# Order of VectorE's work in the second layer: maxima, a low half and the finish

**Trace summary.** How to read it: one execution, slowest core, us unless ns; L and a number is a source line. 1 busy time by engine, 2 the same in 40 slices (tenths; PEclk the granted TensorE clock), 3 DMA queues, 4 the chain that set the end, 5 groups by cost and what they waited for, 6 DMA issues and landing times.

```text
span 1007.5 us, 38534 instructions
## 1 busy us (share of the span) xinstructions
PE 943.3 (94%) x13696; PEld 620.2 (62%) x13696; DVE 856.2 (85%) x4428; ACT 871.3 (86%) x1865; POOL 893.4 (89%) x920
## 2 busy tenths in 40 slices
PE   5899999999999999998889999999999999999865
PEld 2456666666666666665556666666666666666532
DVE  5589999999989999987788988998989998888762
ACT  4599999999999999988888888888888888888761
POOL 3679999999999999989999999999999999999981
PEclk9899999999999999999999999999999999999977
DMA  9159999999999999998799999999999999998985
GB/s 305 39 103 180 190 191 196 200 191 185 196 189 189 186 202 188 185 182 163 152 180 181 184 174 193 184 186 178 179 187 191 185 177 180 167 163 156 160 176 115
DMA packets 510594, 179.00 MB, mean 178 GB/s; under 512 B 458306, under 2 KB 510404, under 8 KB 510404
## 3 DMA queue, kind: packets, MB, share of 16 engines
q1 hardware_dynamic: 510404, 176.56, 92.6%
HBM read 38.08 MB, written 25.17 MB: 63 GB/s over the span
## 4 chain that ended last, share of the span: by engine, by line
PE 38%; ACT 22%; POOL 14%; issue 13%; DVE 6%; DMA 6%; SPq 1%; DVEq 0%; POOLq 0%; ACTq 0%
PE ps_v L920 17%; PE ps_qk L920 11%; ACT scores L557 9%; DMA probsT<-probs 5%; PE ps_o L998 5%; ACT scores L564 5%; ACT probs L578 4%; POOL probs L411 4%; POOL probs L417 4%; POOL scores L398 3%; DVE vals L684 3%; PE ps_s L982 3%; ACT hT L521 2%; PE ps_turn L911 2%; POOL y L423 1%
## 5 line engine op out<-in xcount | busy, mean ns | idle before, releaser
L723 DVE CUSTOM_DVE_ANT_0 scores<-ps_s,bias 128x128 f32<-128x128 f32 x1536 | 342.1, 285 | 1.2 <-issue 0.8
L920 PE MATMUL ps_qk<-hT,w 128*128 128x512 f16 x1152 | 271.2, 381 | 0.0
L557 ACT ACTIVATE scores<-scores,log_top 128x128 f32<-128x128 f32 x768 | 237.3, 392 | 1.4 <-POOL log_top L405 0.2
L417 POOL TENSOR_TENSOR probs<-scores,probs 128x768 f16<-128x768 f32 x128 | 210.6, 1645 | 8.7 <-ACT probs L572 3.5
L411 POOL TENSOR_TENSOR probs<-scores,probs 128x768 f16<-128x768 f32 x128 | 211.1, 1650 | 5.5
L920 PE MATMUL ps_v<-w,hT 128*128 128x384 f16 x1152 | 211.1, 329 | 0.0
L398 POOL TENSOR_TENSOR scores<-scores,top 128x768 f32<-128x768 f32 x128 | 188.2, 1470 | 10.3 <-DVE top L723 10.0
L920 PEld LDWEIGHTS ps_qk<-hT,w 128*128 128x128 f16 x1152 | 113.3, 98 | 123.9 <-issue 2.8
L920 PE MATMUL ps_v<-hT,w 128*128 128x256 f16 x1116 | 142.9, 273 | 17.1 <-DVE vals L684 12.0
L920 PEld LDWEIGHTS ps_v<-w,hT 128*128 128x128 f16 x1152 | 113.5, 99 | 65.7 <-issue 2.7
L998 PE MATMUL ps_o<-vals,probsT 128*128 128x33 f16 x4608 | 137.5, 178 | 14.4 <-DMA probsT<-probs 13.0
(11 more groups left out here) (74 smaller groups left out, 1347.5 us busy)
## 6 DMA issues: line engine op xcount, KB each, us to landing
xin<-in_x_dram SPq DMA_DIRECT2D x64, 192.0 KB, 3.3
x<-y SPq DMA_DIRECT2D x64, 192.0 KB, 3.5
xin<-x SPq DMA_DIRECT2D x64, 192.0 KB, 3.1
out_dram<-y SPq DMA_DIRECT2D x64, 192.0 KB, 3.6
adj_in<-in_adj_dram SPq DMA_DIRECT2D x32, 256.0 KB, 3.8
probsT<-probs SPq DMA_TRANSPOSE x256
scores<-in_L_gnn_Wv_dram SPq DMA_DIRECT2D x2, 576.0 KB, 6.4
scores<-in_L_gnn_Wq_dram SPq DMA_DIRECT2D x2, 576.0 KB, 6.4
```

Source lines behind the costliest of these rows:

```text
L417: nc.gpsimd.tensor_tensor(probs[:, k % 2, 1, SHIFTED:HEADS], scores[:, k % RING, SHIFTED:HEADS], probs[:, k % 2, 0, SHIFTED:HEADS], ALU.su ...
L557: ins = nc.scalar.activation(t, t, ACT.Exp, bias=log_top[:, k % RING, j:j + 1])
L723: ins = nc.vector.tensor_tensor_reduce(scores[:, k % RING, h, :], ps_s[:, j, P * u:P * (u + 1)], bias[:, k // BG % 2, k % BG, :], SCALES[l ...
L920: ins = nc.tensor.matmul(dst, stationary(a, t), moving(b, t), start=(row is None and t == 0 and n == 0), stop=(t == KT - 1 and n == 2))
```

**Timings so far.**

| | before |
|---|---|
| median of the runs | 1012.57 us |
| the profiled execution's own time | 1009.2 us |
| its span | 1007.5 us |
| TensorE busy (PE) | 943.3 us, 94% |
| GpSimd busy (POOL) | 893.4 us, 89% |
| ScalarE busy (ACT) | 871.3 us, 86% |
| VectorE busy (DVE) | 856.2 us, 85% |
| busy in 740 to 960 us: PE, DVE, ACT, POOL | 212.04, 191.74, 187.94, 204.11 us of 220 |

**Reference program.**

```python
h = jnp.maximum(_layernorm(x, axis=-1), 0.0)
x = x + _L0_gnn_ref(h, adj, ...)            # masked attention, bias beta * adj, no output product
h = jnp.maximum(_layernorm(x, axis=-1), 0.0)
x = x + _L1_gnn_ref(h, adj, adj, ...)

# the second layer
q = (x @ Wq.T).reshape(b, n, NUM_HEADS, HEAD)
k = (x @ Wk.T).reshape(b, n, NUM_HEADS, HEAD)
v = (x @ Wv.T + bv).reshape(b, n, NUM_HEADS, HEAD)
bias = (spatial_encoding + edge_encoding)[:, None]
scores = jnp.einsum('bqhd,bkhd->bhqk', q, k) * scale + bias
row_nonzero = jnp.any(scores != 0, axis=-1, keepdims=True)
scores = jnp.where(row_nonzero, scores, -jnp.inf)
p = jnp.nan_to_num(jax.nn.softmax(scores, axis=-1))
out = jnp.einsum('bhqk,bkhd->bqhd', p, v).reshape(b, n, h)
return out @ Wo.T + bo
```

**Patch.** In the branch of VectorE's step that the second layer takes, the first six maxima stand in front of the second piece's low half and the aggregation of the statistics, and the finish stands behind the last six maxima. No instruction is added or removed, and no other engine's order is touched.

```diff
                     if layer_of(t + STAT) is not None:
                         statistics(t + STAT)
+                    if scored:
+                        scores_free(k)
+                        scores_and_tops(k, 0, SHIFTED, s_top_first)
                     if layer_of(t) == 1:
                         qk_low(t, 1)
                     if layer_of(t + STAT) is not None:
                         aggregate(t + STAT)
                     if scored:
-                        scores_free(k)
-                        scores_and_tops(k, 0, SHIFTED, s_top_first)
+                        scores_and_tops(k, SHIFTED, HEADS, s_top_last)
                     if layer_of(t - OUT) == 1:
                         finish(t - OUT)
-                    if scored:
-                        scores_and_tops(k, SHIFTED, HEADS, s_top_last)
```

**Predicted.** TensorE was taken to bound the second layer (busy 212 of 220 us, 7.97 us a step). A ring of 8.5 us a step would add 54 x 0.53 = 28.6 us, giving 1041 us, between 1028 and 1050.

**After the run.** New time over old: 1.0045, so close to no change.

The change made the kernel slower, but by far less than forecast: 1014.46 us (median of 22 runs, 1011.16 to 1017.56) against 1009.59 us for the kernel before in 22 runs beside them. The ratio is 1.0045, 95% interval [1.0032, 1.0058]. The profiled executions have spans of 1013.3 and 1007.5 us at the same mean granted clock (0.981).

What follows compares the result with a forecast made beforehand.

Steps and rivals of the forecast that it cites:

- The main cause: Second layer: TensorE's next first piece waits until VectorE's later finish has read ps_qk, and begins about 0.5 us late.
- the low half of the projection's second piece: On VectorE: ends about 1.3 us later, just when the next values' product wants its bank; costs at most 0.1 us.
- the sum of the ring: From one first piece's product through ScalarE, VectorE and the finish to the next: 8.5 us a step against 7.97.
- From the product to attention's low half: From the first piece's product on TensorE, through ScalarE's rounding of it and of attention, to VectorE's low half: 3.73 us.
- From there to the finish: On VectorE, from attention's low half to the new place of the finish: 4.0 us.
- Finish and release: VectorE's finish takes 0.56 us; the release of ps_qk with TensorE's first weight load takes 0.2 us.
- This delay isn't absorbed: The first piece's product, about 0.5 us late on TensorE, delays every such step, 8.5 us against 7.97.
- the case that the kernel gets faster: Finish still in time, earlier maxima remove TensorE's waits of 0.1 us a step: 1008 us; chance of over 0.2% faster 0.03.
- The number of steps: Steps of the second layer in which a new product follows a finish: 54, each 0.53 us longer.

**Why the prediction was right in direction and wrong in size.**

The prediction was 1041 us (1028 to 1050), 28.6 us more than the 1012.57 us then known for the kernel before. Measured were 1014.46 us, outside the range; the change cost 4.9 us by the medians (ratio 1.0045 [1.0032, 1.0058]). Of the 26.5 us between forecast and measurement 3.0 lie in the median before, which 22 runs put at 1009.59 us; the rest is the cost of the change.

**The main cause, which was predicted.** VectorE's finish, which adds the residual to the output product, reads that product from TensorE's bank ps_qk, and the next step's first piece of the query and key projection is written to the same bank. With the finish behind all twelve row maxima of the step, that product waits for it in nearly every step of the second layer: 38 waits of 0.15 us in 340 us, none in that stretch before, and the step grows from 7.97 to 8.12 us. With the finish moved alone the kernel takes 1.0092 times the time of before (a step of 8.20 us); with the first maxima moved alone it takes 0.9994 times that time; with the finish three maxima (0.63 us) earlier the whole cost is gone (0.9993), and with the finish behind two more small operations it is 1.0123. The reason for the slowdown is therefore shown. So is that the low half of the projection's second piece (VectorE's subtraction for its low fp16 half), which ends later because the first maxima stand ahead of it, is free, as was forecast (at most 0.1 us). It comes just in time: in one step of after it ends at 754.00 us, and the values' product that needs its bank begins at 754.16, 0.32 us behind the turned rows' product, the same distance as before.

**The step that failed: the sum of the ring.** The ring runs from the first piece's product over ScalarE's rounding of it and of attention to VectorE's low half of attention (predicted 3.73 us), from there to the finish (4.0), through the finish (0.56) and its release of the bank (0.2) to the next such product: 8.5 us, against 7.97 for the step before. It measured 3.56 + 3.86 + 0.70 = 8.12 us. All the terms were too long. The largest part, some 0.2 of 0.37 us, has one reason: the first two were distances between starts in a trace in which this ring did not bind, and they held waits for things outside it.

- From the product to attention's low half, 3.73 became 3.56. Before, ScalarE began to round the values 0.64 us after the first piece's rounding (746.01 to 746.65), because it waited for VectorE to bring the values, which ended at 746.62. When the product came later the values were ready, and the distance fell to 0.50 (749.96 to 750.46).
- From there to the finish, 4.0 became 3.86. Six maxima up to the finish took 1.36 us before (748.98 to 750.34), but the finish had waited for the output product, which ended at 750.20; undisturbed, six take 1.25 and 1.24 us. With the finish moved alone this leg is 3.93, so about half of the 0.14 us went with that wait, and the other half is what the first maxima's place ahead of the low half saves.
- Finish and release, 0.76 became 0.70, and of the 0.2 us for the release 0.15 were needed (finish begun at 755.24 with 0.55 us, product at 755.94).

Each error is small, 0.17, 0.14 and 0.06 us, in a sum of 8.5; but only what the ring exceeds 7.97 by is paid, and 0.37 of the forecast 0.53 us a step were these.

**"This delay isn't absorbed": it recurs, but it is smaller in the step than at the product.** The forecast had the product begin about 0.5 us late and the step grow by as much. The delay does come again in each step. But measured from the values' product, the first piece begins 0.31 us later and the step grows by 0.15 only, since the 0.17 us which TensorE had waited ahead of the second piece for the values go away. The forecast counted such waits (0.1 us) only in the case that the kernel gets faster. They are not to be taken off the ring's sum a second time: the measured 8.12 us of the ring are the step as they stand, and the wait for the values is the 0.14 us that left its first leg.

**The number of steps** was too high as well. The forecast was 54; the step of 8.12 us holds for 45. From the 46th finish on VectorE has no row statistics left to take (the last at 881.78 us), and the next steps by the finish are 7.60, 7.97 and 7.98 us. By the starts of the finishes, counted from the first, the kernel after is 6.8 us behind at the 46th and 5.5 us at the last, as the drain at the end gave some back.

**What stays open.** The medians differ by 4.9 us and the profiled spans by 5.8 us. That is within the scatter: the ratio's interval comes to 3.2 to 5.9 us, and the profiled execution of after lies 0.6 us above its median, that of before 0.4 us below. Why the drain gives back 1.3 us was not followed up. With the first maxima moved alone the profiled execution has seven waits for the transposed probabilities (2.5 us in 560 to 900 us) that neither before nor after has in TensorE's list; what causes them, and how often, is open too.

The Trainium skill, in "Perfetto Trace Analysis", section "Matmuls", says that independent groups of matmuls should rotate through different PSUM banks so that one group's evacuation overlaps the next one's products. The traces agree in this much: ps_qk takes the first piece and the output product in turn, and as soon as its reader comes late, TensorE stands for 0.15 us a step. More banks for it were not tried. That page also says, in "Optimizing Scalar/DVE Operations", that the write acknowledgement at the end of an operation overlaps with the next instruction; the trace agrees in that a row's duration is longer than what the operation costs its engine: attention's low half is shown with 0.56 us, and VectorE's next operation begins 0.48 us after its start.

**What to carry to other kernels.**

In a software pipeline, write down the ring that a moved operation closes: from the write of the buffer, through all that must come before its reader, back to the next write. Sum it with undisturbed distances only, taken where neither side waits for something outside the ring, because every foreign wait in a term is counted as cost although it shrinks once the ring binds. Below the step's length a ring costs nothing: with the finish behind nine of the twelve maxima it began 1.01 us ahead of TensorE's next product instead of 1.49, and the time did not change. Above the step's length a delay counts in full: a finish that began 0.17 us later and ran 0.03 us longer made each step 0.20 us longer (8.12 to 8.32 us).

**What the runs showed of the hardware.**

The custom maximum operation keeps a steady pace on VectorE when it runs without interruption: 0.21 us from one to the next, though each row is shown with 0.28 or 0.29 us and its read of the accumulator with 0.08. A group of six takes 1.24 or 1.25 us where an ordinary operation follows, and twelve in a row took 2.54 us (751.96 to 754.50 with the finish moved alone), 0.05 us more than two groups with the low half and the aggregation between them. From the end of the finish's row to the start of the product that waited for it are 0.15 us, with the whole change, with the finish moved alone (755.05 to 755.20) and with the finish still later (756.43 to 756.58). TensorE's granted clock did not react to the waits: in 600 to 900 us it is 1.00 of full speed (the higher of its two levels, 2.4 GHz) before, with the change and in all four experiments, also with 0.35 us of idle time in each step.
